# Units of 16 samples, Gram matrices on column strips, and eight tables looked up as one-hot products

**Trace summary.** One profiled execution on the slowest core, in us unless ns is written; L12 is line 12 of the kernel. 1 busy time (PEld: TensorE's weight loads), 2 busy tenths in 40 slices (PEclk: granted clock), 3 DMA queues, 4 the chain that ended last, 5 costly groups with the idle time before them and its releaser, 6 DMA issues.

```text
span 182.1 us, 4106 instructions
## 1 busy us (share of the span) xinstructions
PE 137.7 (76%) x1104; PEld 130.6 (72%) x1104; DVE 82.1 (45%) x334; ACT 76.2 (42%) x323; POOL 119.8 (66%) x131
## 2 busy tenths in 40 slices
PE   0040459975979999855979999858999997787695
PEld 0030359965979979744979899758899896776694
DVE  4000026875180228834360349735721297389301
ACT  0012105865170237734261247635621286388301
POOL 2777777777777777777777777777777777740000
PEclk9999999999699999999699999978999999999999
DMA  1359943433334334334333334343343343320000
GB/s 16 86 149 338 373 140 109 117 100 113 110 97 121 102 104 119 101 104 116 95 113 112 98 114 106 101 117 103 105 117 99 108 118 96 110 86 7 0 0 0
DMA packets 8483, 19.67 MB, mean 108 GB/s; under 512 B 2882, under 2 KB 3266, under 8 KB 8468
## 3 DMA queue, kind: packets, MB, share of 16 engines
q0 software_dynamic: 6048, 16.52, 31.5%
q1 hardware_dynamic: 1988, 2.99, 5.1%
q10 hardware_dynamic: 432, 0.00, 0.1%
HBM read 19.51 MB, written 0.00 MB: 107 GB/s over the span
## 4 chain that ended last, share of the span: by engine, by line
POOL 36%; PE 23%; issue 14%; DVE 11%; DMA 10%; SPq 3%; POOLq 1%; ACT 0%; DVEq 0%
POOL emb L179 36%; PE gram_ps L359 10%; DVE dots L136 8%; DMA emb<-in_tables,rows 5%; DMA dense<-in_dense_t 5%; PE mlp_ps L369 4%; PE gram_ps L369 4%; PE embT_ps L343 3%; DVE embT L262 3%; PE mlp_ps L379 2%; SPq L145 2%; DMA ids_sb<-in_ids 1%; POOLq L44 1%; DVE rows L254 1%; SPq L146 1%
## 5 line engine op out<-in xcount | busy, mean ns | idle before, releaser
L179 POOL DMA_INDIRECT emb<-in_tables,rows x126 | 119.3, 947 | 40.6 <-issue 37.5
L359 PE MATMUL gram_ps<-embT 128*128 128x128 f32 x512 | 67.7, 290 | 4.7 <-DVE embT L262 4.3
L359 PEld LDWEIGHTS gram_ps<-embT 128*128 128x128 f32 x512 | 64.7, 205 | 6.1 <-DVE embT L262 4.9
L136 ACT ACTIVATE dots<-gram_ps 32x32 f32<-32x32 f32 (+3 forms) x272 | 50.2, 185 | 36.8 <-PE gram_ps L359 33.8
L343 PE MATMUL embT_ps<-ident,emb 128*128 128x128 f32 x256 | 38.0, 295 | 32.9 <-DMA emb<-in_tables,rows 32.9
L136 DVE COPY dots<-gram_ps 32x32 f32<-32x32 f32 (+3 forms) x272 | 51.2, 188 | 19.3 <-PE gram_ps L359 15.4
L343 PEld LDWEIGHTS embT_ps<-ident,emb 128*128 128x128 f32 x256 | 31.3, 151 | 35.8 <-DMA emb<-in_tables,rows 24.9
L262 DVE COPY embT<-embT_ps 128x512 f32<-128x512 f32 (+1 forms) x34 | 22.3, 660 | 32.9 <-DMA dense<-in_dense_t 20.1
L202 ACT ACTIVATE embT<-embT_ps 128x512 f32<-128x512 f32 (+1 forms) x34 | 19.5, 572 | 25.1 <-PE embT_ps L343 24.6
L369 PE MATMUL mlp_ps<-dots,w 128*128 128x128 f32 x128 | 15.3, 278 | 4.4 <-DVE dots L136 4.4
L369 PEld LDWEIGHTS mlp_ps<-dots,w 128*128 128x128 f32 x128 | 14.6, 192 | 5.2 <-issue 3.1
(11 more groups left out here) (14 smaller groups left out, 10.8 us busy)
## 6 DMA issues: line engine op xcount, KB each, us to landing
emb<-in_tables SPq DMA_DIRECT2D x256, 1.0 KB
w<-in_w SPq DMA_DIRECT2D x8, 256.0 KB, 5.3
emb<-in_tables,rows POOLq DMA_INDIRECT x126, 2.8
w<-in_w SPq DMA_DIRECT2D x1, 512.0 KB, 8.8
ids_sb<-in_ids SPq DMA_DIRECT2D x1, 65.0 KB, 2.1
dense<-in_dense_t SPq DMA_DIRECT2D x1, 32.0 KB, 8.3
w<-in_w ACTq DMA_DIRECT2D x1, 1.0 KB, 1.9
b<-in_b ACTq DMA_DIRECT2D x1, 2.0 KB, 1.8
```

The source lines that it names most:

```text
L136: return copy(dst, src.rearrange("i g j -> i j g"), *args)
L179: pool.indirect_dma_start(emb[:, slot, :], None, tables, bass.IndirectOffsetOnAxis(rows[h][:, g:g + 1], 0),).then_inc(signal(k, slot), 16)
L359: last = pe.matmul(gram_ps[n % 2][:, g, :], e, e, start=(c == 0), stop=(c == CHUNKS - 1))
```

**Timings so far.**

- Time, median of 3 runs: 185.79 us (184.2 to 185.94)
- Profiled execution: its own time, its span: 183.91 us, 182.1 us
- TensorE matmul, weight load: busy: 137.7 us, 130.6 us
- VectorE, ScalarE, GpSimd: busy: 82.1 us, 76.2 us, 119.8 us
- Bytes moved by DMA: 19.67 MB
- Granted TensorE clock, mean: 0.972

**Computes.**

```python
e = jnp.stack([tbl_0[ids[:, 0]], ..., tbl_31[ids[:, 31]]], axis=1)   # 512 x 32 x 256
dots = jnp.einsum('bnd,bmd->bnm', e, e)
z = dots[:, iu, ju]                                  # iu < ju: 496 pairs
h = jnp.concatenate([z, dense_ctx], axis=1)          # 512 x 512
h = jnp.maximum(h @ W_top1 + b_top1, 0.0)            # 512
h = jnp.maximum(h @ W_top2 + b_top2, 0.0)            # 256
y = h @ W_top3                                       # 1
```

**Change tried.** A unit is now 16 samples in four parts of eight fields each; one gather fetches a part (16 samples x 8 fields). The Gram matrix of each sample is a product of its own, 32 columns by 32, written to one of four strips of 32 partitions; up to four units share one PSUM bank before their blocks are copied. The fields are reordered so that eight tables of 1,000 rows come last. For samples 256 to 511 those eight aren't gathered: each table is loaded whole, split into a rounded part and the rest, and multiplied on TensorE by one-hot columns made from the ids; so units 16 to 31 have three gathered parts. One part comes over single-row transfers instead of two groups. The last eight units go through the layers in batches of 64, 32 and 32 samples, with layer 1 on column strips. Weights are loaded in portions between tables and single rows.

```diff
+PICKED = (20, 22, 23, 25, 26, 28, 30, 31)
+PICKED_UNIT = 16
+RAW = 2
+SPREADS = [(4 * n, 4) for n in range(7)] + [(28, 2), (30, 1), (31, 1)]
+BATCHES = [(0, 8), (8, 8), (16, 8), (24, 4), (28, 2), (30, 2)]
+STYLE = ["dense", "dense", "dense", "pair", "quad", "quad"]
+PIECES = {8 * b_ + (10 if b_ == 0 else 9) + n_: (b_, n_) for b_ in range(3) for n_ in range(6)}
+SINGLE = [(UNITS - 2, 0)]
...
         def _(sp):
+            def load_table(f):
+                if f >= RAW:
+                    sp.wait_ge(high_done, f - RAW + 1)
+                    sp.wait_ge(low_done, f - RAW + 1)
+                sp.dma_start(picked_sb[:, f, :],
+                             picked_ids[f, :].partition_broadcast(P)).then_inc(picked_here[f], 16)
+                sp.dma_start(raw[:, f % RAW, :, :], picked_tables[f]).then_inc(raw_here[f % RAW], 16)
...
             for i in range(0, SINGLE_ROWS, AT_ONCE):
+                n = i // AT_ONCE
+                if n % 2 == 0 and n // 2 + RAW < len(PICKED):
+                    load_table(n // 2 + RAW)
+                if n < JO // 2:
+                    for j in (2 * n, 2 * n + 1):
+                        sp.dma_start(w1[:, j, :], w1_in[:, j, :]).then_inc(w1_here, 16)
+                if n == JO // 2:
+                    sp.dma_start(w2[:, :, :], w2_in).then_inc(w2_here, 16)
...
         def _(pool):
-            with pool.Fori(0, BATCHES - 1) as k:
-                gathers(k)
-            gathers(LAST)
+            for u in range(UNITS):
+                if u >= RING:
+                    pool.wait_ge(transposed, u - RING + 1)
+                for g in range(gathered_parts(u)):
+                    if (u, g) in SINGLE:
+                        continue
...
+                    pool.indirect_dma_start(
+                        emb[:, u % RING, g, :], None, tables,
+                        bass.IndirectOffsetOnAxis(rows[:, g, u:u + 1], 0),
+                    ).then_inc(emb_here[u % RING][g], 16)
...
         def _(act):
+            def split_table(f):
...
+                act.activation(high[:, f % SPLIT, :, :], raw[:, f % RAW, :, :],
+                               ACT.Copy).then_inc(high_done, 1)
+            def take_pick(f, c):
+                act.wait_ge(pick_done, CHUNKS * f + c + 1)
+                evict_pick(act.activation, f, c, ACT.Copy).then_inc(pick_act, 1)
...
         def _(dve):
+                if u >= PICKED_UNIT:
+                    dve.wait_ge(pick_act, CHUNKS * len(PICKED))
+                    at = UNIT * (u - PICKED_UNIT)
+                    dve.tensor_copy(embT[:, u % HELD, :, :, FIELDS - len(PICKED):],
+                                    pickedT[:, :, at:at + UNIT, :])
+            def split_table(f):
...
+                for s in range(0, ROWS_EACH, 2):
+                    last = dve.tensor_tensor(low[:, f % SPLIT, s:s + 2, :], raw[:, f % RAW, s:s + 2, :],
+                                             high[:, f % SPLIT, s:s + 2, :].bitcast(fp32), ALU.subtract)
+            def one_hots(f):
...
+                for s in range(ROWS_EACH):
+                    dve.tensor_scalar(onehot[:, f % SPLIT, s, :], picked_sb[:, f, :],
+                                      float(PICKED_ROWS - 1), slot_row[:, s:s + 1],
+                                      ALU.min, ALU.is_equal).then_inc(onehot_done, 1)
...
         def _(pe):
-                for g in range(unit(k, n)[1]):
-                    for c in range(CHUNKS):
-                        e = embT[:, n % 2, c, g, :]
-                        last = pe.matmul(gram_ps[n % 2][:, g, :], e, e,
-                                         start=(c == 0), stop=(c == CHUNKS - 1))
+                for s in range(SLOTS):
+                    slot = SLOTS * (u - SPREADS[k][0]) + s
+                    for c in range(CHUNKS):
+                        for t in range(STRIPS):
+                            e = embT[:, u % HELD, c, STRIPS * s + t, :]
+                            last = pe.matmul(gram_ps[k % 2][FIELDS * t:FIELDS * (t + 1), slot, :], e, e,
+                                             start=(c == 0), stop=(c == CHUNKS - 1))
+            def pick(f, c):
+                if c == 0:
+                    pe.wait_ge(low_done, f + 1)
+                if CHUNKS * f + c >= 1:
+                    pe.wait_ge(pick_act, CHUNKS * f + c)
+                for s in range(ROWS_EACH):
...
+                    for n, part in enumerate((high, low)):
+                        last = pe.matmul(pick_ps(), part[:, f % SPLIT, s, P * c:P * (c + 1)],
+                                         onehot[:, f % SPLIT, s, :],
+                                         start=(s == 0 and n == 0), stop=(s == ROWS_EACH - 1 and n == 1))
+            def layer1_strips(b):
...
+                    for j in range(0, JO, strips):
+                        for t in range(strips):
+                            last = pe.matmul(banks(b)[0][n * t:n * (t + 1), :], dots[:, j + t, columns(b)],
+                                             w1[:, j + t, :], start=(j == 0), stop=(j == JO - strips))
...
+            for u in range(UNITS - 1):
+                transposes(u, range(gathered_parts(u)))
+                if u >= 1:
+                    gram(u - 1)
+                if u < PICKED_UNIT:
+                    pick(*divmod(u, CHUNKS))
+                if u == 10:
+                    pe.wait_ge(dense_here, 16)
+                    pe.wait_ge(w1_here, 16 * JO)
...
+                if u in PIECES:
+                    b, n = PIECES[u]
+                    if n < M1:
+                        layer1_piece(b, n)
+                    elif n == M1:
+                        layer2(b)
+                    else:
+                        layer3(b)
...
+            u = UNITS - 1
+            transposes(u, (0,))
+            gram(u - 1)
+            layer2(3)
+            transposes(u, (1,))
+            layer3(3)
+            layer1_strips(4)
+            transposes(u, (2,))
+            gather_strips(4)
+            gram(u)
+            layer2(4)
+            layer1_strips(5)
+            layer3(4)
+            gather_strips(5)
+            layer2(5)
+            layer3(5)
```

More of the change, by code:

```diff
@@ L9, with until, gathered_parts, spread_of @@
 P = 128
[L10 to L21, removed]
+STRIPS = 4
 CHUNKS = DIM // P
-JO = FIELDS // SPG
-QUAD_SAMPLES = QUAD * SPG
+JO = FIELDS // STRIPS
 M1 = HIDDEN1 // P
 M2 = HIDDEN2 // P
-LAST = BATCHES - 1
-TABLE_ROWS = 80500
-SINGLE = 2
-AT_ONCE = 8
-SINGLE_ROWS = SINGLE * P
-def build_program(nc, tables, ids, tail_ids, dense_t, w1_in, b1_in, w2_in, b2_in, w3_in, y_out):
+UNIT = 16
+UNITS = SAMPLES // UNIT
+PARTS = FIELDS // JO
+SLOTS = UNIT // STRIPS
+RING = 8
+HELD = 3
+TABLE_ROWS = 80500
+PICKED = (20, 22, 23, 25, 26, 28, 30, 31)
+PICKED_ROWS = 1000
+ROWS_EACH = 8
+ORDER = [f for f in range(FIELDS) if f not in PICKED] + list(PICKED)
+PICKED_UNIT = 16
+PICKED_FROM = UNIT * PICKED_UNIT
+PICKED_N = SAMPLES - PICKED_FROM
+RAW = 2
+SPLIT = 2
+SPREADS = [(4 * n, 4) for n in range(7)] + [(28, 2), (30, 1), (31, 1)]
+BATCHES = [(0, 8), (8, 8), (16, 8), (24, 4), (28, 2), (30, 2)]
+STYLE = ["dense", "dense", "dense", "pair", "quad", "quad"]
+HOME = [0, 0, 0, 1, 2, 3]
+PLACE = {}
+for n_ in range(7):
+    PLACE.setdefault(4 * n_ + 4, []).append((n_, 0))
+    PLACE.setdefault(4 * n_ + (5 if n_ < 3 else 4), []).append((n_, 1))
+PLACE[30] = [(7, 0), (7, 1)]
+PIECES = {8 * b_ + (10 if b_ == 0 else 9) + n_: (b_, n_) for b_ in range(3) for n_ in range(6)}
+SINGLE = [(UNITS - 2, 0)]
+SINGLE_ROWS = len(SINGLE) * P
+AT_ONCE = 8
+def until(b, **each):
+    return sum(each.get(style, 0) for style in STYLE[:b])
+def gathered_parts(u):
+    return PARTS if u < PICKED_UNIT else PARTS - 1
+def spread_of(u):
+    return next(k for k, (first, n) in enumerate(SPREADS) if first <= u < first + n)
+def spreads_until(u):
+    return sum(1 for first, n in SPREADS if first + n <= u)
+def build_program(nc, tables, ids, single_ids, picked_ids, slot_rows, picked_tables, dense_t, w1_in, b1_in, w2_in, b2_in, w3_in, y_out):
     from contextlib import ExitStack
@@ L39, in build_program @@
     fp32 = mybir.dt.float32
+    fp32r = mybir.dt.float32r
     int32 = mybir.dt.int32
@@ L117, in build_program @@
         block = ctx.enter_context(nc.Block())
[L119 to L135, removed]
-            return copy(dst, src.rearrange("i g j -> i j g"), *args)
+        own = [[ps[:, :, :].rearrange("d g s -> d (g s)") for ps in embT_ps[r]] for r in range(2)]
@@ new lines, in y_ps, with columns, spread @@
+        def y_ps(b, first, n):
+            at = 2 * UNIT * BATCHES[b][1] + first
+            return banks(b)[0][0:1, at:at + n]
+        def columns(b):
+            first, n = BATCHES[b]
+            return slice(UNIT * first, UNIT * (first + n))
+        def spread(copy, k, t, q, *args):
+            first, n = SPREADS[k]
+            skip = 1 if q == 0 else 0
+            n_slots = SLOTS * n
+            src = gram_ps[k % 2][FIELDS * t:FIELDS * (t + 1), 0:n_slots, JO * q + skip:JO * (q + 1)]
```

(285 more changed lines are left out.)

303 lines of the change are left out of this document (150 added, 153 removed).

**Estimate beforehand.** The prediction took TensorE to end last, a few microseconds behind GpSimd: some 147 us of work and a 12 us wait, given as a span near 163 us, plus 2 us more of time, for 165 us, between 153 and 188.

**Outcome.** Change in run time: -8.1%.

The changed kernel takes 170.57 us (median; 168.98 to 173.44) where the kernel before takes 185.0: a ratio of 0.919, with a 95% interval of 0.909 to 0.929. The profiled execution took 170.24 us, with a span of 168.4 us. The ratio leaves out the longest of the four runs (173.44 us), which fell in a slower state.

A forecast was written before the change was run, and what follows sets the result against it.

The forecast's parts named there:

- The gathers: On GpSimd: 111 gathers left, 1.25 us apart, the last starting at 141.7 us and landing near 144.5 us.
- TensorE ends last, not GpSimd: At the kernel's end: TensorE probably finishes a few microseconds behind GpSimd, which alone would allow a span near 156 us.
- The Gram matrices: On TensorE: 2,048 passes at a quarter of an old pass's time each, near 60 us; before, 512 passes, 57 us.
- such an overlap: On TensorE: overlapping strips would make the 2,048 small Gram passes cheaper than near 60 us; no size given.
- The rival case: On TensorE: unhidden strip weight loads, 0.056 us per pass, 115 us of Gram passes, end near 205 us; slower: chance 0.16.
- the main sum: On TensorE: some 147 us of work, plus some 12 us of waiting at the start, for a span near 163 us.
- The one-hot products and the layers: On TensorE: 256 new one-hot products of 256 columns, about 27 us; layers staying near 35 us.
- The tail: Behind the last gather's landing: one unit's Gram matrices and layers for 32 samples, estimated at 11 us.
- The wait for the first one-hot product: Early on TensorE: the first such product must wait some 12 us for its table and the split of it.

**Why the prediction came out as it did.**

The forecast was 165 us within 153 to 188, and faster; measured were 170.57 against 185.0.

**The main cause of the gain is the saved gathers, and strips make them affordable.** With the one-hot lookup alone taken out again the kernel took 185.0 us, its 127th gather starting at 161.17 us. With the Gram matrices alone back on products of 128 columns it took 183.62 us: the gathers ended at 142.82 us, but TensorE, busy for 75.5 of the 76 us from 66 to 142 us, ended at 181.5. Only the two together move the end by more than 1%.

**The gathers: right.** The forecast was 111 gathers 1.25 us apart, the last starting at 141.7 us; it started at 143.78. The first began 0.8 us sooner than assumed (3.39 us), but the gathers got longer: 107.8 us of GpSimd together, where 111 of the former 0.947 us are 105.1.

**TensorE ends last, not GpSimd: right**, but the sum behind it was not. The Gram matrices were put at 60 us, a quarter of an old pass for each of the 2,048 new ones. That step failed: a unit's 64 passes took about 0.7 us, 0.011 us each, some 23 us in all (their records, with the pipeline behind each and some stretches at a lower clock, cover 27.4 us), because products on different strips overlap. The forecast named such an overlap as possible, but put no price on it. The Trainium skill, "TensorE: Matmul & The Clock Gate", section "Packing small matmuls", gives a measured speedup of 2.38 for three column tiles with 512 moving columns. The trace agrees that strips overlap; no run here has strip products one at a time, so it shows no such factor: four passes on four strips came in 43 ns, one wide pass in 112 ns. The Trainium skill, "TensorE: Matmul & The Clock Gate", section "Back-to-back issue gap", gives a floor of about 25 ns for a single matmul of 1 to 64 columns; passes over four strips came every 10.8 ns here, so for them the measurement decides. The rival case, a strip's pass at 0.056 us and 205 us in all, did not come about for the same reason; its 205 us also left out the wait of 12 us that the main sum counts.

**The one-hot products and the layers were put too low.** Sixteen one-hot products of 256 columns took 2.0 to 2.1 us in thirteen of sixteen groups, and 3.2 to 3.6 us in the other three (3.55 us where the granted clock was 0.54), so some 37 us, not 27. The layers were put at 35 us. The three full batches take some 28, and the last 128 samples, cut into 64, 32 and 32, another 18. Part of the surplus is that a pass of layer 2 takes 0.11 to 0.12 us for 32 columns as for 128, so that three small batches take 6 us for it instead of 2; another 3.2 us go into adding up the strips of layer 1.

**The tail: this step failed too.** Eleven microseconds were forecast behind the landing of the last gather; there were 21.8, from near 146.6 to 168.4 us. Eleven is about what follows the last transposes (11.4 us, in which layers of the 32 samples before still have a share). But these came at 157.02 us, because layers of earlier samples stand before them in TensorE's program. Without the layers of the batch of 64 they came at 148.64 us and the kernel took 162.26.

**That the time lay only 5.6 us off is in part luck.** The forecast's span of 163 us was 147 us of work on TensorE, a wait of 12, and about 4 us that no term names. TensorE was busy 138.7 us, because the Gram matrices were put much too high and the one-hot products and layers too low, and idle for the other 29.7 us of 168.4. Too much work and too little waiting all but cancelled.

**The wait for the first one-hot product was put down to its table; most of it wasn't.** The forecast had 12 us for the first table and its split. TensorE waited 3.5 us for that split, behind 10.4 us for the very first gathered part, which the kernel before has too (10.9 us). A wait that the forecast didn't have came on top: 9.2 us for gathers that took up to 9.0 us to land beside the table loads. But with six of the eight tables not loaded (their lookups used the first two again) the gathers landed sooner, in 3.9 us instead of 6.8 from 30 to 60 us, and the time was the same, 170.17 us: TensorE caught up, waited for the gathers near 120 us, and ran its next layer passes at half the clock. So the late landings cost nothing at the end. The wait for the first split stands in that run too; what it alone costs isn't shown.

What stays open is whether another order of the last layers does better. One batch of 128 at the end took 169.12 us, no difference that the intervals show; other orders weren't tried.

**What to carry to other kernels.**

When one engine's issue rate sets the pace, work moved off it to an engine that is nearly full pays little unless that engine gets cheaper elsewhere (here 1% without, 8% with): time both halves of such a change alone. A tail is estimated from the engine's program order, from the last landing through all that is queued in front of it, not from the last piece of data alone. And a wait that is removed early can be worth nothing, as here, where the same engine meets the pace-setter again later.

**What the runs showed of the hardware that was not expected.**

Four products of 32 columns on four column strips cost far less than a quarter each of the wide one: 64 passes in 0.69 us beside 16 wide ones in 1.79 us, weight loads included.

Cutting a batch doesn't cut its weight-bound passes: 16 passes of layer 2 took 1.95 to 2.05 us whether 32, 64 or 128 columns were moving, with the weight loads busy for about 1.9 us of it.

Five gathers took 1.24 to 1.45 us instead of 0.95. Each began while VectorE was in a group of subtractions of two SBUF operands, four of them within 0.3 us of its start (for instance 30.22 after 30.12, 75.14 after 75.09 us) and one 0.84 us after it (88.18 after 87.34); other gathers that began inside such groups took 0.94 to 1.01 us. With the one-hot lookup taken out, and with it the table loads and the subtractions, no gather but the first (1.09 us) took over 0.96 us. Whether the subtractions cause it wasn't tried alone.
